# Value products in front of the key projection, and norm and gate work in front of the key rotation, in a fused attention and expert kernel on eight cores

## The chip, the cores and the metric

The kernel runs on all 8 cores of one Trainium2 chip. Each core takes 2 of the 16 sequences, and no core talks to another. The metric is the device time of the slowest core in microseconds (us). A difference of about 0.3% (0.8 us here) is what a measurement of this kernel can tell from no change.

## The reference, cut to what matters

Each sequence has 512 tokens of width 128. A macaron block is computed: half a mixture-of-experts layer, attention, half a mixture-of-experts layer, each on a layer-normed input and with a residual.

```
x = x + 0.5 * ffn(layernorm(x))      # 8 experts, top 2 by a softmax router
x = x + attn(layernorm(x))           # 16 heads of 64, rotary on 32 of the 64, causal
x = x + 0.5 * ffn(layernorm(x))
# attn
Q, K, V = x @ W_qkv ;  Q, K = rotary(Q), rotary(K)
out = softmax(mask(Q @ K.T) / 8) @ V ;  return out @ W_o
# ffn
out[t] = sum over the top-2 experts e of p[t,e] * (x[t] @ Wi[e]) @ Wo[e]
```

## The kernel before

**Tiling.** A sequence lies as 4 tiles of 128 tokens. Attention goes by head pairs: 8 pairs for each of the 2 sequences (batches), 16 rounds in all, one after the other. The first norm and expert layer of batch 0 are a prologue, the last ones of batch 1 an epilogue; everything else of the norms and experts is spread over the rounds by tables written out by hand (EXTRAS for TensorE and ScalarE, VECTOR for VectorE's norm and router work). Every engine has its own program in a fixed order, and semaphores join them; no scheduler reorders anything.

**A round on TensorE** (`body`, lines 630 to 659). The scores of a pair come in three units per head: unit 0 (`scores(b, p, 0)`, line 498, 512 columns), unit 1 (384 and 128 columns), unit 2 (256 columns). In order: scores of unit 0; transposes of the previous pair's last probabilities (line 512); the query projection of the pair after next (lines 474, 475, 478: three products of 512 columns, high and low parts of the split weights); scores of unit 1; the key projection of the pair after next (the same three lines); the value products of the previous pair (`weigh_values`, line 532: probabilities times V, 16 instructions, weights 64 columns wide); eight transposes of unit 0's probabilities; `spread_den` (line 545, the reciprocals of the softmax sums, transposed); scores of unit 2; transposes of unit 1; and, between and behind these, the extras: value projections ("V"), expert products ("Y1", "Y2", lines 386 to 388), norm transposes ("T", line 406), router logits ("L", line 416), output projections ("O", line 565). Projections, extras and `spread_den` take turns in two PSUM banks: whoever comes next waits until the unit that was last in its bank has been read (`claim`).

**A round on VectorE** (`body`, lines 1203 to 1234). Row maxima with the mask for unit 0 (line 1097); the rotation of the query (a multiply, line 1056, and a shuffle, line 1057, both out of the projection's bank); maxima of unit 1; the rotation of the key; then what VECTOR has at places "b", "c" and "d"; maxima of unit 2; extras and place "n"; `normalise` (line 1122); place "e"; `invert` (lines 1107 and 1110, the reciprocals of the softmax sums and their spread into a wide tile). At place "b" stand, in four of the rounds, `gates` ("P1" in pair 2 of batch 0, "P2" in pair 5 of batch 1: seven small instructions, lines 975 to 997), the norm statistics ("S" in pair 5 of batch 0, lines 876 to 903), and the centred tokens ("A2" in pair 1 of batch 1, line 912). "G1" (lines 940 to 966) ranks the experts at place "e" of pair 1, and `weigh_experts` (line 1013) reads expert products out of their bank.

**GpSimd** (POOL) multiplies and adds the rotated halves: for the query and for the key one multiply (line 1264) and one add (line 1270) each, behind the shuffle. In pairs 0, 1 and 2 of batch 0 it then makes low parts of weights (line 1335). At pair 5 of batch 0 it takes the root of the norm (line 1255) between the two instructions of the key, because `sum_rotated` runs its `between` there:

```
pool.wait_ge(shared_read_dve, ...)                       # the key's shuffle
pool.tensor_tensor(rot..., ALU.mult)                     # 1264
between()                                                # the norm's root, 1255
pool.tensor_tensor(rot..., ALU.add)                      # 1270
```

The normed tokens (line 918, place "n" of pair 5) wait for that root; TensorE's transposes "T" (line 406) wait for them, one by one.

Of the kernel before, what the change touches and what calls it, by code (L numbers as in the profile page):

```python
# [121 lines left out]
def before(p):  # L122
    return (0, p - 1) if p else (-1, NPAIR - 1)


def after(p, ahead):
    return (0, p + ahead) if p + ahead < NPAIR else (1, p + ahead - NPAIR)
# [63 lines left out]
def build(nc, x, w_qkv, w_o, w_r, w_i, w_out, cos_q, sin_q, cos_k, sin_k, ident_d, rank_d, mask_d, out):  # L191
    outer = ExitStack()
    with outer:
# [23 lines left out]
        with ExitStack() as st:  # L217
# [131 lines left out]
            def unit_no(pair, u, a):  # L349
                return pair * 6 + 2 * u + a  # L350
# [11 lines left out]
            def pair_no(b, shift, p):  # L362
                return (b + shift) * NPAIR + p
# [8 lines left out]
            with nc.Block() as block:  # L372

                @block.tensor
                def _(pe):
# [127 lines left out]
                    def turn_probs(b, sh, p, u, heads=(0, 1)):  # L503

                        pair = pair_no(b, sh, p)
                        for a in heads:

                            pe.wait_ge(exp_done, unit_no(pair, u, a) + 1)
                            for i in UNITS[u]:
                                for j in range(i + 1):  # L510
                                    at, to = PROB_AT[i] + j * P, SCORE_AT[i] + j * P
                                    mm = pe.transpose(unit_bank(pair, u, a)[:, to:to + P], probs[:, a, at:at + P], ident[:, :])  # L512
                            mm.then_inc(pt_ready, 1)

                    def weigh_values(b, sh, p, start=False, parts=(0, 1)):

                        k = pair_no(b, sh, p)

                        pe.wait_ge(pt_copied, unit_no(k, 1 + parts[0], 1) + 1)
                        if p in (0, NPAIR // 2):  # L520

                            pe.wait_ge(shared_read_act, shared.read["act"]("V", b, sh, QT - 1 if p == 0 else 2 * QT - 1))
                        if not start:

                            pe.wait_ge(o_done, k)
                        for j in [3, 2, 1, 0][2 * parts[0]:2 * parts[-1] + 2]:
                            if j == 1:

                                pe.wait_ge(pt_copied, unit_no(k, 2, 1) + 1)
                            for a in range(2):  # L530
                                hd = 2 * p + a
                                mm = pe.matmul(banks[a * DK:(a + 1) * DK, O_BANK, j * P:S],  # L532
                                               V[:, j, hd * DK:(hd + 1) * DK],
                                               probsT[:, a, j, j * P:S], start=(j == QT - 1), stop=(j == 0),
                                               skip_group_check=True)
                        if parts[-1]:
                            mm.then_inc(pv_ready, 1)
# [92 lines left out]
                    def body(b, first, last):  # L630
                        for p in range(NPAIR):
                            sh, pp = before(p)
                            nsh, pn = after(p, 2)
                            started, more = not (first and p == 0), not (last and nsh)

                            scores(b, p, 0)
                            if started:
                                turn_probs(b, sh, pp, 2)
                                if more:
                                    project(b, nsh, pn, ("Q",))  # L640
                                run(extras(p, "mid", first, last), b)
                            scores(b, p, 1)
                            if not started:
                                run(extras(p, "mid", first, last), b)
                            else:
                                if more:
                                    project(b, nsh, pn, ("K",))
                                weigh_values(b, sh, pp, first and p == 1)
                            turn_probs(b, 0, p, 0)
                            if started:  # L650
                                spread_den(b, sh, pp)
                            scores(b, p, 2)
                            run(extras(p, "post", first, last), b)
                            turn_probs(b, 0, p, 1, (0,))
                            run(extras(p, "end", first, last), b)
                            turn_probs(b, 0, p, 1, (1,))
                            if not started:
                                project(b, nsh, pn)
                            run(extras(p, "late", first, last), b)
# [196 lines left out]
                def _(dve):  # L856
# [194 lines left out]
                    def rotate(b, sh, p, n):  # L1051

                        r = pair_no(b, sh, p) % 3
                        o = bank_of("K" if n else "Q", b, sh, p)
                        swap = [(i + ROPE // 2) % ROPE for i in range(ROPE)]
                        dve.tensor_tensor(rot[:, r, n, :], o, tables[:, n, :], ALU.mult)  # L1056
                        dve.stream_shuffle(rot[:, r, n + 1, :], o, mask=swap).then_inc(shared_read_dve, 1)  # L1057
# [28 lines left out]
                    def maxima(b, p, u):  # L1086

                        pair = pair_no(b, 0, p)
                        for a in range(2):

                            dve.wait_ge(scores_ready, unit_no(pair, u, a) + 1)
                            if pair:

                                dve.wait_ge(pt_ready, unit_no(pair - 1, u, a) + 1)
                            for i in UNITS[u]:
                                at, cols = SCORE_AT[i], slice(PROB_AT[i], PROB_AT[i] + (i + 1) * P)
                                mx = dve.tensor_tensor_reduce(probs[:, a, cols], unit_bank(pair, u, a)[:, at:at + (i + 1) * P],  # L1097
                                                              causal[:, S - (i + 1) * P:S], -1.0, 3e38, ALU.add, ALU.min,
                                                              negmax[:, a, i:i + 1])
                            mx.then_inc(max_done, 1)  # L1100
# [64 lines left out]
                    def own(b, p, place, first, last):  # L1165

                        for unit, sh in jobs(VECTOR, p, place, first, last):
                            {"S": norm_stats, "A": norm_apply, "G": rank_experts, "P": gates}[unit[0]](unit[1:], b, sh)
# [34 lines left out]
                    def body(b, first, last):  # L1203
                        for p in range(NPAIR):
                            sh, pp = before(p)
                            nsh, pn = after(p, 2)
                            started, more = not (first and p == 0), not (last and nsh)

                            maxima(b, p, 0)
                            own(b, p, "a", first, last)  # L1210
                            if not started:
                                rotate(0, 0, 1, 0)
                            elif more:
                                rotate(b, nsh, pn, 0)
                            run(extras(p, "mid", first, last), b)
                            maxima(b, p, 1)
                            if started and more:
                                rotate(b, nsh, pn, 2)
                            own(b, p, "b", first, last)
                            own(b, p, "c", first, last)  # L1220
                            own(b, p, "d", first, last)
                            maxima(b, p, 2)
                            run(extras(p, "post", first, last), b)
                            own(b, p, "n", first, last)
                            if started:
                                normalise(b, sh, pp, first)
                            run(extras(p, "end", first, last), b)
                            own(b, p, "e", first, last)
                            invert(b, 0, p)
                            if not started:  # L1230
                                rotate(b, nsh, pn, 0)
                                rotate(b, nsh, pn, 2)
                            own(b, p, "f", first, last)
                            run(extras(p, "late", first, last), b)
# [245 lines left out]
```

## Time and profile before

| what | value |
|---|---|
| median of 3 runs | 256.62 us (255.94 to 256.71) |
| the profiled execution's own time | 256.27 us |
| its span (first to last instruction, slowest core) | 254.5 us |
| spans of the 8 cores | 252.7 to 254.5 us |
| granted TensorE clock, all cores | 0.987 to 0.993 of full speed |
| busy: PE, DVE, ACT, POOL | 93%, 73%, 62%, 49% of the span |

The span is 1.8 us under the execution's own time. Most of a round's idle time lies on engines other than PE, so a change is worth what it does to PE's order in time, or to the engine that PE waits for at that place. In the rows below a number at the start is the time from the span's start; PE's starts are measured, its ends are modelled, so a step on PE is read from one start to the next.

### The profile page before, as it was taken

The numbers are of one execution on the slowest core, as the hardware profiler recorded it, in microseconds if no ns is written. First come the engines' busy times: TensorE is split into PE (matmuls) and PEld (weight loads), VectorE is DVE, ScalarE is ACT, GpSimd is POOL, SyncE is SP. The second block draws the span as 40 slices with busy tenths as digits, with TensorE's granted clock in tenths as the row PEclk, the third lists the DMA queues.
The fourth block names the chain that finished last, engine by engine and source line by source line (L and its number), as shares of the span: only waits on it lengthen the run. The fifth ranks groups of instructions, "written<-read, shape, count | busy, mean of one in ns | idle before, by whom it ended". The sixth has DMA issues, their size and how long they took to land.

```text
span 254.5 us, 4465 instructions; the slowest of 8 cores (252.7 to 254.5 us)
## 1 busy us (share of the span) xinstructions
PE 236.0 (93%) x1418; PEld 157.8 (62%) x1418; DVE 186.4 (73%) x629; ACT 158.5 (62%) x488; POOL 125.2 (49%) x124
## 2 busy tenths in 40 slices
PE   7899987799989999989999999999999999999980
PEld 6688755466555757555766675565758556667760
DVE  3497688776997886987766649778585995753596
ACT  2257238377748365677668676778766679682733
POOL 3035449594649767856280807263543340404854
PEclk9999999999999999999999999999999999999996
DMA  6990000000000000000000000000000000000011
GB/s 99 318 331 24 0 0 1 0 3 1 0 4 0 0 3 1 1 3 0 0 3 0 1 3 1 0 3 0 0 4 0 0 3 1 1 3 0 0 41 41
DMA packets 4326, 5.69 MB, mean 22 GB/s; under 512 B 592, under 2 KB 2896, under 8 KB 4176
## 3 DMA queue, kind: packets, MB, share of 16 engines
q1 hardware_dynamic: 3744, 5.22, 7.2%
q10 hardware_dynamic: 560, 0.20, 0.3%
q8 instruction: 11, 0.18, 0.3%
q14 instruction: 11, 0.09, 0.1%
HBM read 4.89 MB, written 0.52 MB: 21 GB/s over the span
## 4 chain that ended last, share of the span: by engine, by line
PE 78%; DVE 8%; ACT 6%; POOL 3%; DMA 2%; issue 2%; SPq 0%; DVEq 0%; POOLq 0%; ACTq 0%
PE banks L498 16%; PE banks L512 14%; PE banks L532 13%; PE banks L565 6%; PE banks L393 5%; PE banks L474 4%; PE banks L386 4%; PE banks L387 3%; PE banks L388 3%; ACT probs L752 3%; PE banks L478 3%; PE banks L475 3%; DMA probsT<-in_L_ffn_Wo_dram 2%; PE banks L545 2%; ACT probsT L764 2%
## 5 line engine op out<-in xcount | busy, mean ns | idle before, releaser
L752 ACT ACTIVATE probs<-probs,negmax 128x512 f32<-128x512 f32 (+3 forms) x128 | 70.6, 556 | 24.3 <-DVE negmax L1097 24.3
L1097 DVE CUSTOM_DVE_ANT_0 probs<-banks,causal 128x512 f32<-128x512 f32 (+3 forms) x128 | 56.0, 485 | 31.0 <-PE banks L498 30.8
L764 ACT ACTIVATE probsT<-banks 128x512 f32<-128x512 f32 (+3 forms) x128 | 48.6, 435 | 31.3 <-PE banks L512 31.0
L1264 POOL TENSOR_TENSOR rot<-rot,tables 128x512 f32<-128x512 f32 x30 | 38.8, 1293 | 59.4 <-DVE rot L1057 58.2
L512 PEld LDWEIGHTS banks<-ident,probs 128*128 128x128 f32 x320 | 34.9, 141 | 29.5 <-ACT probs L752 14.1
L498 PE MATMUL banks<-rot 64*128 64x512 f32 (+3 forms) x256 | 47.2, 468 | 1.7 <-ACT probsT L764 1.7
L512 PE MATMUL banks<-ident,probs 128*128 128x128 f32 x320 | 46.5, 280 | 0.0
L1270 POOL TENSOR_TENSOR rot<-rot 128x512 f32<-128x512 f32 x30 | 38.4, 1281 | 2.4
L532 PE MATMUL banks<-probsT,V 128*64 128x128 f32 (+3 forms) x256 | 38.2, 439 | 0.4 <-ACT probsT L764 0.4
L498 PEld LDWEIGHTS banks<-rot 64*128 64x128 f32 x256 | 20.8, 185 | 18.4 <-ACT probsT L764 8.7
L752 ACT ACTIVATION_READ_ACCUMULATOR probs<-probs,negmax 128x1 f32 x128 | 24.6, 192 | 0.0
L532 PEld LDWEIGHTS banks<-probsT,V 128*64 128x64 f32 x256 | 15.9, 136 | 13.7 <-issue 10.1
L393 PE MATMUL banks<-zeros 128*128 128x512 f32 x82 | 22.5, 420 | 1.3 <-POOL zeros L1340 1.3
L1284 POOL TENSOR_TENSOR Z<-Z 128x512 f32<-128x512 f32 x8 | 10.5, 1318 | 25.8 <-DVE Z L1013 25.6
L1057 DVE STREAM_SHUFFLE rot<-banks 128x512 f32<-128x512 f32 x30 | 22.1, 736 | 0.0
L1056 DVE TENSOR_TENSOR rot<-banks,tables 128x512 f32<-128x512 f32 x30 | 20.6, 686 | 0.5 <-PE banks L478 0.5
L393 PEld LDWEIGHTS banks<-zeros 128*128 128x128 f32 x82 | 16.2, 203 | 4.8 <-POOL zeros L1340 1.3
L474 PE MATMUL banks<-xT_hi,W_hi 128*128 128x512 f32 x32 | 15.2, 475 | 0.9 <-issue 0.9
L565 PE MATMUL banks<-WoT,OT 128*128 128x128 f32 x128 | 15.7, 276 | 0.0
L565 PEld LDWEIGHTS banks<-WoT,OT 128*128 128x128 f32 x128 | 15.1, 192 | 1.0 <-issue 0.8
L386 PE MATMUL banks<-M_hi,xT_hi 128*128 128x512 f32 x32 | 13.7, 428 | 0.4 <-DVE xT_lo L932 0.4
L1335 POOL TENSOR_TENSOR W_lo<-wn,W_hi 128x512 fp32r<-128x512 f32 x6 | 7.7, 1288 | 10.6 <-DVE gate L997 8.9
(103 smaller groups left out, 340.6 us busy)
## 6 DMA issues: line engine op xcount, KB each, us to landing
wn<-in_L_attn_W_qkv_dram SPq DMA_DIRECT2D x1, 1024.0 KB, 7.9
probsT<-in_L_ffn_Wi_dram SPq DMA_DIRECT2D x2, 256.0 KB, 5.1
probsT<-in_L_ffn_Wo_dram SPq DMA_DIRECT2D x2, 256.0 KB, 5.6
wn<-in_L_attn_W_qkv_dram SPq DMA_DIRECT2D x1, 512.0 KB, 10.4
WoT<-in_L_attn_W_o_dram SPq DMA_DIRECT2D x1, 512.0 KB, 11.0
tables<-in_cos_q_dram SPq DMA_DIRECT2D x1, 256.0 KB, 8.2
tables<-in_sin_q_dram SPq DMA_DIRECT2D x1, 256.0 KB, 8.6
tables<-in_cos_k_dram SPq DMA_DIRECT2D x1, 256.0 KB, 8.7
```

Of the source, the lines that this page charges most:

```text
L386: pe.matmul(o, l_hi, r_hi, start=True, stop=False)
L393: pe.matmul(o, zeros[:, 0:P], zeros[:, :], start=True, stop=True)
L474: pe.matmul(o, W_hi[:, w, cols], xT_hi[""][:, :], start=True, stop=False)
L498: mm = pe.matmul(unit_bank(pair, u, a)[:, at:at + n], rot[OWN[a], r, 0, q], rot[OWN[a], r, 2, 0:n], start=(i == UNITS[u][0]), stop=(i == U ...
L512: mm = pe.transpose(unit_bank(pair, u, a)[:, to:to + P], probs[:, a, at:at + P], ident[:, :])
L532: mm = pe.matmul(banks[a * DK:(a + 1) * DK, O_BANK, j * P:S], V[:, j, hd * DK:(hd + 1) * DK], probsT[:, a, j, j * P:S], start=(j == QT - 1 ...
L565: mm = pe.matmul(o[:, i * P:(i + 1) * P], OT[:, p, i * P:(i + 1) * P], WoT[:, p, :], start=(p == pairs[0] and (i == 0 or last and i == QT ...
L752: ex = act.activation(probs[:, a, cols], probs[:, a, cols], ACT.Exp, scale=-1.0, bias=negmax[:, a, i:i + 1], accum_out=den[:, p % 2, i, a: ...
L764: cp = act.activation(probsT[:, a, 0:i + 1, i * P:(i + 1) * P], of.rearrange("p (j c) -> p j c", c=P), ACT.Copy)
L1097: mx = dve.tensor_tensor_reduce(probs[:, a, cols], unit_bank(pair, u, a)[:, at:at + (i + 1) * P], causal[:, S - (i + 1) * P:S], -1.0, 3e38 ...
L1264: pool.tensor_tensor(rot[:, r, n + 1, :], rot[:, r, n + 1, :], tables[:, n + 1, :], ALU.mult).then_inc(sin_done, 1)
L1270: pool.tensor_tensor(rot[:, r, n, :], rot[:, r, n, :], rot[:, r, n + 1, :], ALU.add).then_inc(qk_sum, 1)
```

## The change

Two moves. On TensorE, in the 13 rounds that have a key projection ahead (pairs 1 to 7 of batch 0, pairs 0 to 5 of batch 1), the previous pair's value products come directly behind the scores of unit 1, and the key projection behind them. On VectorE, the key's rotation comes behind places "b", "c" and "d"; that changes the order in the four rounds that have something there. The orders of ScalarE and GpSimd stay as they are.

```
                             else:
+                                weigh_values(b, sh, pp, first and p == 1)
                                 if more:
                                     project(b, nsh, pn, ("K",))
-                                weigh_values(b, sh, pp, first and p == 1)
                             turn_probs(b, 0, p, 0)
...
                             maxima(b, p, 1)
-                            if started and more:
-                                rotate(b, nsh, pn, 2)
                             own(b, p, "b", first, last)
                             own(b, p, "c", first, last)
                             own(b, p, "d", first, last)
+                            if started and more:
+                                rotate(b, nsh, pn, 2)
                             maxima(b, p, 2)
```

TensorE, pair 2 of batch 0, from the scores of unit 1 (384 and 128 columns) to `spread_den`; the other 12 rounds move alike. First before, then now:

```order
L498 MATMUL banks<-rot 128x128 x2
L474 MATMUL banks<-xT_hi,W_hi 128x512
L475 MATMUL banks<-xT_hi,W_lo 128x512
L478 MATMUL banks<-xT_lo,W_hi 128x512
L532 MATMUL banks<-probsT,V 64x128 x2
L532 MATMUL banks<-probsT,V 64x256 x2
L532 MATMUL banks<-probsT,V 64x384 x2
L532 MATMUL banks<-probsT,V 64x512 x2
L512 MATMUL banks<-ident,probs 128x128 x8
```

```order
L498 MATMUL banks<-rot 128x128 x2
L532 MATMUL banks<-probsT,V 64x128 x2
L532 MATMUL banks<-probsT,V 64x256 x2
L532 MATMUL banks<-probsT,V 64x384 x2
L532 MATMUL banks<-probsT,V 64x512 x2
L474 MATMUL banks<-xT_hi,W_hi 128x512
L475 MATMUL banks<-xT_hi,W_lo 128x512
L478 MATMUL banks<-xT_lo,W_hi 128x512
L512 MATMUL banks<-ident,probs 128x128 x8
```

The key's three products now stand between the value products and the transposes of unit 0.

VectorE, pair 5 of batch 0, between the maxima of unit 1 and those of unit 2 (the norm statistics of the next batch):

```order
-L1056 TENSOR_TENSOR rot<-banks,tables 128x512
-L1057 STREAM_SHUFFLE rot<-banks 128x512
 L876 MEMSET carrier 128x1
 L893 BN_STATS stats<-X 128x6 x4
```

```order
 L899 BN_AGGR meanvar<-stats 128x2 x4
 L903 TENSOR_SCALAR var_eps<-meanvar 128x4
+L1056 TENSOR_TENSOR rot<-banks,tables 128x512
+L1057 STREAM_SHUFFLE rot<-banks 128x512
 L1097 ISA probs,negmax<-banks,causal 128x256
```

The statistics now run first and the key's rotation last. In pair 2 of batch 0 and pair 5 of batch 1 the seven gate instructions, in pair 1 of batch 1 the four instructions of line 912 stand in the same way in front of the rotation.

## Rows read from the trace of the kernel before

**Rows 1.** The chain that ended last: shares of the span by engine.

```profile
PE 78%; DVE 8%; ACT 6%; POOL 3%; DMA 2%; issue 2%; SPq 0%; DVEq 0%; POOLq 0%; ACTq 0%
```

**Rows 2.** Timeline of PE, pair 5 of batch 0: start, us, engine, line, operation, out<-in.

```profile
103.44 1.14 PE L498 MATMUL banks<-rot 64*128 64x384 f32 x8
104.51 0.50 PE L474 MATMUL banks<-xT_hi,W_hi 128*128 128x512 f32 x1
...
105.08 0.40 PE L478 MATMUL banks<-xT_lo,W_hi 128*128 128x512 f32 x1
105.41 2.37 PE L532 MATMUL banks<-probsT,V 128*64 128x128 f32 x16
107.72 1.09 PE L512 MATMUL banks<-ident,probs 128*128 128x128 f32 x8
```

**Rows 3.** Timeline of PE: eight transposes behind expert products, pair 4 of batch 0.

```profile
97.42 0.39 PE L388 MATMUL banks<-M_hi,xT_lo 128*128 128x512 f32 x1
97.65 1.03 PE L512 MATMUL banks<-ident,probs 128*128 128x128 f32 x8
98.44 0.48 PE L386 MATMUL banks<-M_hi,xT_hi 128*128 128x512 f32 x1
```

**Rows 4.** Timeline of PE: eight transposes behind scores, pair 2 of batch 0.

```profile
70.11 1.09 PE L512 MATMUL banks<-ident,probs 128*128 128x128 f32 x8
70.95 0.47 PE L386 MATMUL banks<-M_hi,xT_hi 128*128 128x512 f32 x1
```

**Rows 5.** Timeline of PE: scores, then value products, where no key is projected (batch 1).

```profile
208.74 1.14 PE L498 MATMUL banks<-rot 64*128 64x384 f32 x8 [0.28 <-ACT probsT L764]
209.81 2.37 PE L532 MATMUL banks<-probsT,V 128*64 128x128 f32 x16
```

**Rows 6.** Timeline of DVE, pair 5 of batch 0: key rotation, end of statistics, normed tokens.

```profile
106.16 0.69 DVE L1056 TENSOR_TENSOR rot<-banks,tables 128x512 f32<-128x512 f32 x1
...
106.77 0.74 DVE L1057 STREAM_SHUFFLE rot<-banks 128x512 f32<-128x512 f32 x1
...
108.73 0.34 DVE L903 TENSOR_SCALAR var_eps<-meanvar 128x4 f32<-128x4 f32 x1
...
110.60 1.77 DVE L918 TENSOR_SCALAR xn<-X,meanvar,rstd 128x128 f32<-128x128 f32 x4
```

**Rows 7.** Timeline of POOL, pair 5 of batch 0: key multiply, root, key add.

```profile
107.77 1.28 POOL L1264 TENSOR_TENSOR rot<-rot,tables 128x512 f32<-128x512 f32 x1
109.15 1.02 POOL L1255 TENSOR_TENSOR rstd<-var_eps,minus_half 128x4 f32<-128x4 f32 x1
110.25 1.27 POOL L1270 TENSOR_TENSOR rot<-rot 128x512 f32<-128x512 f32 x1
```

**Rows 8.** Tile xn, 100 to 115 us: count, durations in ns (min/median/max), first and last start.

```profile
L918 DVE TENSOR_SCALAR xn<-X,meanvar,rstd x4: 333/334/997, 110.6 to 112.0; 128x128 f32<-128x128 f32 x4
```

**Rows 9.** Timeline of PE: scores of unit 0, pair 6 of batch 0.

```profile
112.68 1.13 PE L498 MATMUL banks<-rot 64*128 64x512 f32 x4
```

**Rows 10.** Timelines of DVE and PE, pairs 2 and 3 of batch 0.

```profile
68.40 1.30 DVE L984 TENSOR_TENSOR taken<-rank,rank_table 128x32 f32<-128x32 f32 x1
...
74.50 1.28 DVE L1013 TENSOR_TENSOR Z<-banks,gate 128x512 f32<-128x512 f32 x2
...
75.28 0.47 PE L474 MATMUL banks<-xT_hi,W_hi 128*128 128x512 f32 x1 [0.91 <-issue]
```

**Rows 11.** Timelines of PE, POOL and DVE, pair 1 of batch 0: scores, low weights, ranks.

```profile
51.68 1.14 PE L498 MATMUL banks<-rot 64*128 64x384 f32 x8
...
58.72 1.29 POOL L1335 TENSOR_TENSOR W_lo<-wn,W_hi 128x512 fp32r<-128x512 f32 x1
...
60.59 0.42 DVE L943 TENSOR_TENSOR ge<-logit 128x256 f32<-128x256 f32 x1
```

**Rows 12.** Timeline of DVE, pair 3 of batch 0: the wide copy of the reciprocals.

```profile
85.85 1.25 DVE L1110 COPY inv_wide<-inv_den 128x512 f32<-128x512 f32 x1
```

**Rows 13.** Timeline of DVE, pair 1 of batch 1: the centred tokens.

```profile
157.37 1.96 DVE L912 TENSOR_SCALAR xn<-X,meanvar 128x128 f32<-128x128 f32 x4
```

More of the change, by code:

```diff
@@ L645, in body @@
                             else:
+                                weigh_values(b, sh, pp, first and p == 1)
                                 if more:
                                     project(b, nsh, pn, ("K",))
-                                weigh_values(b, sh, pp, first and p == 1)
                             turn_probs(b, 0, p, 0)
@@ L1216, in body @@
                             maxima(b, p, 1)
-                            if started and more:
-                                rotate(b, nsh, pn, 2)
                             own(b, p, "b", first, last)
@@ L1221, in body @@
                             own(b, p, "d", first, last)
+                            if started and more:
+                                rotate(b, nsh, pn, 2)
                             maxima(b, p, 2)
```

## The prediction, as it was put on record before the changed kernel ran

> **What bounds the kernel now.** I read the chain that ended last first: PE holds 78% of it, DVE 8%, ACT 6% [rows 1]. Then PE's timeline, round by round: in most rounds each block starts where the one before it lets it, with no wait between, and the reader is to look at the step from one start to the next [rows 2]. So an order on PE costs what its steps cost, and two kinds of place can move the time: steps between unlike blocks, and the few waits that PE has for DVE. Of those, two lie near this change: the query projection of pair 3 in batch 0, which sat idle for 0.91 us until DVE had read an expert product [rows 10], and the norm transposes of pair 5, which wait for tokens that DVE writes at 110.60 [rows 6, 9]. The third view is DVE beside POOL, for instructions that last far longer than their kind: four normed tiles of one shape took 333 to 997 ns [rows 8].
>
> **Part 1: the order on PE.** From the scores of unit 1 to the key projection is 1.07 us, from its first to its third product 0.57, from there to the value products 0.33, and these take 2.31 until the transposes [rows 2]: 4.28 in all. Now the value products follow the scores. Where no key is projected that step is 1.07 too [rows 5]. From value products to a projection no row exists. I take the 2.31 that lead to the transposes; the bounds are 0.1 less and 0.1 more, the difference between a third product that is followed by value products (0.33, [rows 2]) and one followed by transposes (0.23, [rows 3]). Then 0.57 and 0.23 to the transposes: 1.07 + 2.31 + 0.57 + 0.23 = 4.18, so 0.10 is saved. The eight transposes themselves take 0.79 behind such products [rows 3] and 0.84 behind scores [rows 4]; before they stood behind value products, so 0.05 more. **0.15 us per round**, in 13 rounds. In five of them (pairs 1, 2 and 5 of batch 0, pairs 1 and 5 of batch 1) PE is held by another engine and I cost the round by itself below; 8 x 0.15 = **-1.2 us** is left.
>
> The Trainium skill, page "TensorEngine Tiling (Array Packing)", section "Key Properties", says that a change of the tiling mode drains TensorE; the rows agree, since 64-row scores, 64-column value products and full-width products cost a step more where they meet, and the new order has one meeting less. The page "TensorE: Matmul & The Clock Gate", section "Step-by-step: what each phase is for", puts a drain at 128 cycles, at 2.4 GHz an estimate of 0.05 us; by that the saving would be 8 x 0.05 = 0.4 us and the sum below 0.8 us higher. The measured step of 0.10 decides.
>
> What is later for it: the key. Counted from the scores of unit 1, its third product now starts at 1.07 + 2.31 + 0.57 = 3.95 us and ends 0.40 later [rows 2], at 4.35; its rotation on DVE lasts 1.35 (106.16 to the shuffle's end at 107.51, [rows 6]), and POOL's multiply and add follow, 1.28 and 1.27 with 0.1 between two POOL instructions [rows 7]. So POOL is at the key from about 5.8 to 8.5 us behind these scores, where it was at 4.3 to 7.1 in pair 5. DVE has its maxima of unit 1 behind it by then and waits for unit 2, whose scores come after the transposes, so in the plain rounds the rotation is covered. The pair's scores need the sums a round later, also covered. The value products being early help nobody: DVE reads them after the maxima of unit 2.
>
> **Part 2: pair 5 of batch 0.** The norm statistics end at 109.07 (108.73 + 0.34), 1.6 us behind the shuffle [rows 6]. In front of the rotation they start at 106.16 and end at 107.8, just when the key (103.44 + 4.35 = 107.8) is there; DVE loses nothing. But POOL's root stands behind its key multiply. The shuffle now ends at 107.8 + 1.35 = 109.15, the multiply runs from 109.25 to 110.5, the root from 110.6 to 111.65 (1.02). The normed tiles could start at 110.60 and start at 111.7 now. Before, the first of them lasted 0.997 until POOL's add ended (110.25 + 1.27 = 111.52), and the rest went through by 112.37 (110.60 + 1.77), three tiles in 0.77 [rows 6 to 8]. Now the root frees tiles and add in the same moment. If one tile gets through and the add then holds the port: 111.7 + 0.33 + 1.27 = 113.3, the second tile is through 0.1 later and two more take 0.5: 113.9, against 112.37, **+1.5 us**. If all four go through first: 111.7 + 0.33 + 0.77 = 112.8, +0.4. I take +1.5, because the tokens of pair 1 in batch 1, same shape, took 1.96 us for four although they had started ahead of POOL [rows 13]. PE's next scores started at 112.68, 0.3 behind the last tile [rows 9], so the delay lands on PE.
>
> The skill's page "SBUF — State Buffer", section "Who interferes with whom", speaks against this change: a VectorE instruction in a 2-port mode or with two SBUF inputs and a GpSimd instruction exclude each other for the whole instruction. The 997 ns beside 333 show it here. By that rule the pair costs +1.5; if the two shared the port, +0.4.
>
> **Part 3: pairs 1 to 3 of batch 0.** PE's 0.91 at 75.28 waits for the first expert product to be weighed on DVE from 74.50 (1.28 for two, [rows 10]). DVE is late there because three of the seven gate instructions met POOL: "taken" lasted 1.30 [rows 10]. In front of the rotation only one of them meets POOL, which then has nothing to do until the key is shuffled; DVE would be free 2 us earlier, and PE would gain its whole wait (0.91, about 1.3 with the transposes ahead of it, which start late too) and 2 x 0.15. Against it stand two meetings that the late key makes. In pair 1 the low weights follow the key's add; they started at 58.72 and were through at 60.01, ahead of the ranking at 60.59 [rows 11]. Now they start about 60.25 (51.7 + 8.5, [rows 11]) and hold the ranking, some 0.15 earlier itself, until 61.55: 0.95 us late on DVE, and so the maxima and the gates of pair 2. And in pair 2 the key's add then falls on the wide copy of the reciprocals in front of the weighing, which a meeting with POOL can stretch to 1.25 [rows 12]. Walked through with both, the gates and the rotation end at 71.25, the copy is held until 74.15, and the weighing starts at 74.45 instead of 74.50: **-0.1**. Bounds: that, and -1.6.
>
> **Part 4: batch 1.** In pair 1 the four tiles (1.96, [rows 13]) now stand in front of the rotation, which ends at about 159.7 where it was to be done before a value projection takes the key's bank: +0.4, from 0 (tiles through at once) to +0.6. In pair 5, walked through in the same way, the gates and the rotation end 0.8 earlier than the gates did, but the key's add then meets the wide copy there as well: +0.2, bounds -0.4 and +0.2.
>
> **Sum:** -1.2 + 1.5 - 0.1 + 0.4 + 0.2 = **+0.8 us**. The profiled execution took 256.27 us, so 257.1; it stands 0.35 below the median of 256.62, on which the forecast is **257.4 us** (+0.3%, just at the 0.3% that a measurement can tell). With its bounds on the sizes: 256.7 to 258.2.
>
> **Rivals.**
> - *The port does not hold DVE up as I walked it.* The place is DVE beside POOL; it decides if the ranking of pair 1 (0.19 us behind the low weights' start) and the wide copies get in first, and if all four tiles in pair 5 do. For it: margins of 0.2 to 0.8 us. Against: every row of such a meeting shows the later one held. Then -1.2 - 1.6 + 0.4 + 0 - 0.4 = -2.8: 253.8 us, faster. Chance 0.20.
> - *Only pairs 1 to 3 come out well*, pair 5 pays: 0.8 - 1.5 = -0.7, 255.9 us. For it: the root's place behind the key's multiply is fixed by the program, while the meetings in pairs 1 and 2 hang on 0.2 us and 0.8 us. Chance 0.15.
> - *The order on PE saves nothing*: the step into the projection costs 0.1 more behind value products, and the transposes' first weights are no earlier. The bound named in part 1; nothing in the rows excludes it. 0.8 + 1.2 = +2.0: 258.6 us, clearly slower. Chance 0.15.
> - *My forecast*, 0.50.
>
> **Chances.** Faster by over 0.3% (0.8 us): the first rival, a third of the second: 0.25. Slower: a bit over half of the forecast (its sizes go either way about the boundary), and the third rival: 0.43. Within 0.3%: 0.32. The range from 254.9 to 259.1 takes in all but most of the first rival and thin tails.
>
> **What would show it.** Part 1: starts on PE 1.07 from scores to value products, 2.3 to the key, 0.23 from its third product to the transposes. Part 2: line 1255 in pair 5 about 1.5 us later against the scores, one line 918 tile of over 1.2 us, and a gap in front of the norm transposes of some 2.5 us. Part 3: line 943 of pair 1 about 1.4 us long, the gates with one long instruction instead of three, line 1110 of pair 2 over 1 us, and a PE wait that is left at pair 3. I am wrong if the wait at pair 3 is gone, if the root is no later, or if PE's steps around the key add up to 4.28 as before.

## The result, and the profile after

The changed kernel took **258.58 us** in the median of seven runs, the kernel before 256.15 in the same session. One of the seven, of 284.73 us, in which four cores had a mean granted clock of 0.84 to 0.85, is left out of the comparison; the other six took 257.45 to 259.67 us, and their ratio to the kernel before is 1.0083, 95% interval [1.0061, 1.0105]. The change makes the kernel slower by 0.8%. The profiled execution took 258.18 us, its slowest core (core 6) 256.4; the forecast was 257.4, between 254.9 and 259.1.

The chain that ended last moves from PE to the others [rows 1]:

```profile
PE 71%; DVE 11%; ACT 8%; POOL 4%; issue 3%; DMA 2%; SPq 0%; DVEq 0%; POOLq 0%; ACTq 0%
```

PE's timeline on core 6, pair 5 of batch 0 and the start of pair 6, in the columns of [rows 2]; it is to be compared with [rows 2, 9]:

```profile
102.21 1.14 PE L498 MATMUL banks<-rot 64*128 64x384 f32 x8
103.27 2.37 PE L532 MATMUL banks<-probsT,V 128*64 128x128 f32 x16
105.58 0.50 PE L474 MATMUL banks<-xT_hi,W_hi 128*128 128x512 f32 x1
...
106.15 0.39 PE L478 MATMUL banks<-xT_lo,W_hi 128*128 128x512 f32 x1
106.39 1.03 PE L512 MATMUL banks<-ident,probs 128*128 128x128 f32 x8
...
108.42 1.09 PE L512 MATMUL banks<-ident,probs 128*128 128x128 f32 x8
111.90 1.15 PE L406 MATMUL banks<-ident,xn 128*128 128x128 f32 x4 [2.39 <-DVE xn L918]
112.98 2.08 PE L498 MATMUL banks<-rot 64*128 64x512 f32 x4
...
115.76 0.78 PE L474 MATMUL banks<-xT_hi,W_hi 128*128 128x512 f32 x1
```

Three things are to be seen. The steps are 1.06, 2.31, 0.57 and 0.24: 4.18 us, where they were 4.28. PE then sits idle for 2.39 us in front of the norm transposes. And behind that gap the same scores take 2.08 instead of the 1.13 of [rows 9], the first product of the query projection 0.78 instead of the 0.50 of the key's in [rows 2]. The windows of two cores show why (us; busy time and instructions of five engines; then the granted clock; then DMA):

```profile
core 4: us, PE busy (x) PEld busy (x) DVE busy (x) ACT busy (x) POOL busy (x), PEclk, DMA share, GB/s
...
113.00:119.00 6.00, 6.00 (x37) 3.00 (x36) 5.66 (x20) 3.68 (x11) 1.43 (x2) 1.00 0.01 3
...
core 6: us, PE busy (x) PEld busy (x) DVE busy (x) ACT busy (x) POOL busy (x), PEclk, DMA share, GB/s
...
113.00:119.00 6.00, 6.00 (x24) 3.20 (x25) 4.09 (x12) 2.77 (x7) 0.09 (x1) 0.57 0.01 3
```

PE is busy for all six microseconds on both, but core 6 gets through 24 instructions where core 4 gets through 37, at a granted clock of 0.57 against 1.00. In the kernel before all eight cores stood at 1.00 there; its core 7:

```profile
core 7: us, PE busy (x) PEld busy (x) DVE busy (x) ACT busy (x) POOL busy (x), PEclk, DMA share, GB/s
113.00:119.00 6.00, 6.00 (x38) 3.04 (x34) 5.96 (x21) 4.17 (x14) 2.12 (x2) 1.00 0.00 0
```

The eight cores of the changed kernel side by side, with the time from the first scores of pair 6 to those of pair 7:

| core | 4 | 3 | 1 | 5 | 7 | 0 | 2 | 6 |
|---|---|---|---|---|---|---|---|---|
| granted clock, 113 to 119 us | 1.00 | 0.81 | 0.78 | 0.77 | 0.77 | 0.75 | 0.72 | 0.57 |
| round of pair 6, us | 11.38 | 12.33 | 12.68 | 12.73 | 12.75 | 12.76 | 12.97 | 13.78 |

The round follows the clock. With the two levels of 1.00 and 0.50, a clock of 0.57 over 6 us is an estimated 5 us at the lower one, 0.72 to 0.81 some 2 to 3.5 us: core 6 lost most because it stayed low longest. The metric is the slowest core, so it takes the worst of eight.

Behind the gap stands what was forecast. POOL and DVE in pair 5 of batch 0 [rows 6, 7, 8]:

```profile
108.08 1.27 POOL L1264 TENSOR_TENSOR rot<-rot,tables 128x512 f32<-128x512 f32 x1 [1.64 <-DVE rot L1057]
109.31 1.02 POOL L1255 TENSOR_TENSOR rstd<-var_eps,minus_half 128x4 f32<-128x4 f32 x1
110.41 1.26 POOL L1270 TENSOR_TENSOR rot<-rot 128x512 f32<-128x512 f32 x1
...
110.37 2.15 DVE L918 TENSOR_SCALAR xn<-X,meanvar,rstd 128x128 f32<-128x128 f32 x4 [1.07 <-POOL rstd L1255]
...
L918 DVE TENSOR_SCALAR xn<-X,meanvar,rstd x4: 332/334/1387, 110.4 to 112.2; 128x128 f32<-128x128 f32 x4
```

POOL idles 1.64 us for the key's shuffle with the statistics already written, the root waits behind the multiply, and the tiles run beside the add: the first of them takes 1.39, until the add has ended, and the other three go at their usual 0.33.

Pairs 1 to 3 of batch 0 on POOL, DVE and PE of the same core, to be compared with [rows 10 to 12]:

```profile
59.80 1.28 POOL L1335 TENSOR_TENSOR W_lo<-wn,W_hi 128x512 fp32r<-128x512 f32 x1
...
59.98 1.39 DVE L943 TENSOR_TENSOR ge<-logit 128x256 f32<-128x256 f32 x1
...
67.58 1.19 DVE L984 TENSOR_TENSOR taken<-rank,rank_table 128x32 f32<-128x32 f32 x1
...
72.53 1.09 DVE L1110 COPY inv_wide<-inv_den 128x512 f32<-128x512 f32 x1
...
74.32 0.48 PE L474 MATMUL banks<-xT_hi,W_hi 128*128 128x512 f32 x1 [0.25 <-issue]
```

The ranking starts 0.18 behind the low weights and lasts 1.39 for 0.42; one gate instruction is long; the wide copy is held; of PE's wait of 0.91 a quarter is left.

**All rounds at once.** A round is the time from the first scores of a pair to those of the next; here the median of the eight cores in us, to about 0.01, with the spread where it is over 0.3. Rounds not shown differ by 0.05 or less between before and after, or by the plain 0.15.

| round | before | after | e1 | e3 | e4 | e5 | e9 |
|---|---|---|---|---|---|---|---|
| batch 0, pair 1 | 12.08 | 11.91 | 11.90 | 11.90 | 12.07 | 11.91 | 11.91 |
| pair 2 | 11.13 | 11.58 | 11.57 | 11.59 | 11.13 | 10.98 | 10.98 |
| pair 3 | 13.66 (one core 14.94) | 13.99 | 13.99 | 14.26 | 13.66 | 13.63 | 13.62 |
| pair 4 | 13.64 | 13.49 | 13.49 | 13.49 | 13.64 | 13.49 | 13.49 |
| pair 5 | 11.59 | 13.14 | 11.76 | 13.28 | 12.79 | 11.76 | 10.79 |
| pair 6 | 11.52 | 12.74 (11.38 to 13.78) | 11.36 | 12.45 (11.36 to 12.89) | 12.56 (11.51 to 13.12) | 11.36 | 11.43 |
| batch 1, pair 6 | 11.23 | 11.28 | 11.29 | 12.24 | 11.13 | 11.28 | 11.28 |

### The profile page after: what moved, and what is told of

Read it like the earlier page. It is cut to its first block, busy times and chain, and to the rows that moved or that the text cites. A ratio compares the mean times of both kernels' runs of the same rounds, so it can differ in the third digit from the quotient of the medians.

```text
span 256.4 us, 4465 instructions; the slowest of 8 cores (254.3 to 256.4 us)
## 1 busy us (share of the span) xinstructions
PE 237.2 (93%) x1418; PEld 160.5 (63%) x1418; DVE 187.5 (73%) x629; ACT 158.3 (62%) x488; POOL 125.2 (49%) x124
## 4 chain that ended last, share of the span: by engine, by line
PE 71%; DVE 11%; ACT 8%; POOL 4%; issue 3%; DMA 2%; SPq 0%; DVEq 0%; POOLq 0%; ACTq 0%
PE banks L498 15%; PE banks L532 12%; PE banks L512 12%; PE banks L565 6%; PE banks L393 5%; ACT probs L752 4%; PE banks L474 3%; PE banks L386 3%; PE banks L387 3%; PE banks L388 3%; PE banks L475 3%; PE banks L478 3%; ACT probsT L764 3%; DMA probsT<-in_L_ffn_Wo_dram 2%; PE banks L545 2%
## 5 line engine op out<-in xcount | busy, mean ns | idle before, releaser
L498 PE MATMUL banks<-rot 64*128 64x512 f32 (+3 forms) x256 | 48.6, 479 | 2.5 <-ACT probsT L764 2.4
L512 PEld LDWEIGHTS banks<-ident,probs 128*128 128x128 f32 x320 | 36.2, 142 | 21.4 <-issue 14.6
L474 PEld LDWEIGHTS banks<-xT_hi,W_hi 128*128 128x128 f32 x32 | 6.2, 193 | 11.2 <-issue 11.0
```

The costliest lines, as they stand in the source:

```text
L474: pe.matmul(o, W_hi[:, w, cols], xT_hi[""][:, :], start=True, stop=False)
L498: mm = pe.matmul(unit_bank(pair, u, a)[:, at:at + n], rot[OWN[a], r, 0, q], rot[OWN[a], r, 2, 0:n], start=(i == UNITS[u][0]), stop=(i == U ...
```

## The experiments

The theory after the result: the root of pair 5, queued on POOL behind a later key, makes a gap; the gap itself costs 1.5 us, and the fall of the granted clock behind it up to 2.4 more (13.78 against 11.36). The rival: the late key and its meetings with POOL cost a little everywhere, and root and clock are side shows.

### e1: the root in front of the key's multiply

```
 if started and more:
-    sum_rotated(b, nsh, pn, 2, lambda: roots(b, p, "b", first, last))
+    roots(b, p, "b", first, last)
+    sum_rotated(b, nsh, pn, 2)
```

> The changed kernel with one difference on POOL: in pair 5 of batch 0 the root of the norm is issued in front of the key's multiply, not behind it. Theory (the loss is the late root of pair 5 and the fall of TensorE's granted clock behind the gap that it leaves): the root runs at about 108 us, the gap in front of the norm transposes shrinks from 2.4 us to about 1 us or less, the granted clock in pair 6 stays at 1.00 on all cores, and the time is 254.3 to 255.8 us, faster than before by 0.3 to 1.8 us. Rival (the loss is spread over meetings of DVE and POOL at the late key, the root is a small part): about 258, as the changed kernel.

Measured: 255.54 us, ratio to before 0.9968 [0.9952, 0.9985]. The granted clock is 1.00 on all eight cores, the round of pair 5 is back to 11.76, that of pair 6 at 11.36. POOL and PE of its core 7:

```profile
107.38 1.02 POOL L1255 TENSOR_TENSOR rstd<-var_eps,minus_half 128x4 f32<-128x4 f32 x1 [0.18 <-DVE var_eps L903]
108.84 1.28 POOL L1264 TENSOR_TENSOR rot<-rot,tables 128x512 f32<-128x512 f32 x1 [0.45 <-DVE rot L1057]
...
110.46 0.30 PE L406 MATMUL banks<-ident,xn 128*128 128x128 f32 x1 [0.19 <-DVE xn L918]
111.60 0.85 PE L406 MATMUL banks<-ident,xn 128*128 128x128 f32 x3 [0.84 <-DVE xn L918]
112.38 1.13 PE L498 MATMUL banks<-rot 64*128 64x512 f32 x4
```

The root is done before the shuffle is, so it costs the key nothing. With the root in front the whole net loss of the changed kernel is gone, so the rival falls as its main cause; what meetings of the late key cost beside it, e5 shows. Two waits of 0.19 and 0.84 do not move the clock.

### e2: the gap filled, the root as late as in the change

```
 if kind[0] == "T":
-    turn(kind[1:], b, sh)
+    turn(kind[1:], b, sh, 9 if kind == "T" else 0)    # nine products of zeros into the bank ahead
```

> The changed kernel with nine products of zeros on PE (9 x 0.23 = 2.1 us) in front of the norm transposes of pair 5, in the gap in which PE waits for the tokens; they are overwritten. The root stays late. Theory (gap and clock are two separate losses): the wait of the next scores stays, they start at about 113.0 as in the changed kernel, but the granted clock from 113 to 119 us is 1.00 on all cores, the scores of pair 6 go at their usual steps, and the time is 256.0 to 256.6, 2 us below the changed kernel and level with the kernel before. Rival (the clock is a mere companion, or falls all the same): 258.0 to 258.6.

Measured: 257.10 us, ratio to before 1.0022 [1.0000, 1.0045]. That is 0.6% under the changed kernel's ratio, some 1.6 us; in absolute time it lies 0.5 above what was expected, in a session in which the kernel before ran at 256.52. PE of core 4, and a window of core 6:

```profile
110.16 2.34 PE L393 MATMUL banks<-zeros 128*128 128x512 f32 x9
112.74 1.10 PE L406 MATMUL banks<-ident,xn 128*128 128x128 f32 x4 [0.24 <-DVE xn L918]
113.77 1.13 PE L498 MATMUL banks<-rot 64*128 64x512 f32 x4
```

```profile
core 6: us, PE busy (x) PEld busy (x) DVE busy (x) ACT busy (x) POOL busy (x), PEclk, DMA share, GB/s
...
113.00:119.00 6.00, 6.00 (x37) 3.09 (x38) 5.11 (x19) 4.16 (x13) 1.98 (x2) 1.00 0.00 0
```

The round of pair 5 stays at 13.02, so the wait is all there; the clock is 1.00 on all eight cores, and the round of pair 6 is 11.37. Products that compute nothing win back what the clock took, and nothing else.

### e3 and e4: each half of the change alone

e3 is the kernel before with TensorE's move only, e4 with VectorE's move only (one hunk of the change each).

> The kernel before with TensorE's half of the change alone: value products in front of the key projection, while VectorE still rotates the key ahead of the norm and gate work. Theory: each plain round is 0.15 shorter (1.2 in all), but in pair 5 the norm statistics stand behind a rotation that ends 1.65 later, so the root is later by 1.7 or more, the gap on PE is at least as long as in the changed kernel and the clock falls; the gates of pairs 1 to 3 start later too: 258.5 to 260.5. Rival (the late key as such costs nothing, VectorE's order is what hurts): 255 to 255.5.

Measured: e3 260.39 us, ratio 1.0151 [1.0126, 1.0176].

> The kernel before with VectorE's half of the change alone: norm and gate work in front of the key rotation, while TensorE still projects the key ahead of the value products. Theory: no 0.15 per round; the statistics of pair 5 end before the key's shuffle, and the root still stands behind the key's multiply on POOL, which comes about 1.6 later than before because the statistics go first; the gap and the fall of the clock remain in part: 257.0 to 259.5. Rival (the root is late only when the key is projected late): 255.5 to 256.5.

Measured: e4 258.38 us, ratio 1.0083 [1.0051, 1.0115].

Both are slower, and both have the long rounds of pair 5 (13.28 and 12.79) and the clock below 1.00 in pair 6, on six and on five cores. The root comes 7.26 and 6.91 us behind the scores of unit 1, where it came 5.7 behind them in the kernel before. So it is late by either half: by TensorE's because the key itself is later (and the statistics wait behind its rotation), by VectorE's because the statistics go first and push the key's shuffle back. The two halves separate the rest. The 0.15 of the plain rounds comes with TensorE's half alone (pair 4: 13.49 against 13.64), and so does the loss in pairs 2 and 3 (11.59 and 14.26); with VectorE's half alone those rounds are as before. VectorE's half takes back 0.27 of pair 3 and the 1.0 us that e3 loses in pair 6 of batch 1, whose cause was not looked for. So the second half of the change is worth having with the first; alone it differs from the kernel before only in pairs 5 and 6 of batch 0, the root's place, and by 0.1 for the better in pair 6 of batch 1.

### e5 and e6: the low weights earlier on POOL

e5 is e1 with this; e6 moves the low weights of pair 2 as well, into pair 1 behind its wide copy:

```
 roots(b, p, "b", first, last)
+if first and p == 1:
+    lower_weights(4)             # was behind the key's sums
 sum_rotated(b, nsh, pn, 2)
```

> As e1 (root of pair 5 in front of the key's multiply), and the low weights that pair 1 makes on POOL stand in front of its key sums, in the 1.6 us in which POOL waits for the key. Theory (the rounds from pair 2 to 4, 11.57 and 13.99 us in e1 against 11.13 and 13.66 on seven cores of before, are longer because these low weights, behind the later key, hold the ranking for 1 us): the ranking of pair 1 takes 0.42, the round of pair 2 falls to 11.0, that of pair 3 to 13.5 to 14.0, and the time to 254.5 to 255.2. Rival (the rounds are longer because of the late key itself): the ranking may be short, but the rounds stay, and the time is 255.5 as in e1.

Measured: e5 254.29 us, ratio 0.9912 [0.9891, 0.9934], 0.2 under what was expected. POOL and DVE of its core 5:

```profile
56.36 1.28 POOL L1335 TENSOR_TENSOR W_lo<-wn,W_hi 128x512 fp32r<-128x512 f32 x1
57.84 1.27 POOL L1264 TENSOR_TENSOR rot<-rot,tables 128x512 f32<-128x512 f32 x1 [0.20 <-DVE rot L1057]
...
60.79 0.41 DVE L943 TENSOR_TENSOR ge<-logit 128x256 f32<-128x256 f32 x1
```

The low weights fit into time in which POOL had waited, the ranking takes 0.41, and the rounds of pairs 2 and 3 are 10.98 and 13.63. The 0.45 and 0.33 that the change cost there came from that one meeting.

> As e5, and the low weights that pair 2 makes are made in pair 1, behind its wide copy of the reciprocals, where POOL idles for 5 us. Theory: POOL is free of them when pair 2's wide copy and the expert weighing of pair 3 run, the wait for the weighing (0.25 us) is gone, the round of pair 3 takes 13.5, and the time is 254.0 to 254.8. Rival (they hold nobody there): no difference from e5.

Measured: e6 254.53 us, ratio 0.9924 [0.9904, 0.9943]; the round of pair 3 is 13.57. The time lies in the range that was expected, but there is no difference from e5, as the rival had it: in e5 already the query projection of pair 3 had no wait left. The second set held nobody who was waited for.

### e7 and e8: was the wait at pair 3 typical?

e7 is the kernel before with only the low weights of pair 2 moved; e8 is the kernel before once more.

> The kernel before unchanged, for a second profiled execution: is the wait at pair 3 that the prediction read on the slowest core (a round of 14.93 us) common to the cores? Theory: it is one core's chance, the rounds of pair 3 are 13.66 on at least six cores. Rival: 14.9 on most.

In e8 six cores have a round of pair 3 of 13.66 and two of 14.94. In the first execution it was one core, core 7, and it was the slowest, whose rows the page shows. Two rows of DVE and one of POOL on core 7, and the same two of DVE on core 0, of the kernel before:

```profile
69.73 1.31 DVE L992 TENSOR_TENSOR chosen<-expo,taken 128x32 f32<-128x32 f32 x1
71.15 1.27 DVE L997 TENSOR_TENSOR gate<-chosen,inv_scaled 128x32 f32<-128x32 f32 x1
...
71.08 1.29 POOL L1335 TENSOR_TENSOR W_lo<-wn,W_hi 128x512 fp32r<-128x512 f32 x1
...
69.48 0.19 DVE L992 TENSOR_TENSOR chosen<-expo,taken 128x32 f32<-128x32 f32 x1
69.78 1.07 DVE L997 TENSOR_TENSOR gate<-chosen,inv_scaled 128x32 f32<-128x32 f32 x1
```

On core 0 "chosen" slips in between two POOL instructions, on core 7 it does not, and "gate" is held by one POOL instruction more, the low weights.

> The kernel before, with only the low weights of pair 2 moved into pair 1 as in e6. Theory (the wait at pair 3 that the prediction built on, 0.91 us, comes from low weights that meet a third gate instruction, on some cores of some executions): the round of pair 3 is 13.66 on all eight cores, none at 14.9, and the time is 255.3 to 256.0, at or a little below before. Rival (the wait belongs to the order of before): a core at 14.9 remains in about as many executions, the time is that of before.

Measured: e7 255.78 us, ratio 0.9968 [0.9954, 0.9982]. No core is at 14.9; three are at 13.91, which was not expected. On these three "chosen" was held (1.31) and "gate" was not (0.19), as no low weights stood behind the key's add. So the wait at pair 3 did come from the low weights, and on some cores only. e5, in the same session, is 1.5 us below e7; but e7 moves another set of low weights than e5, and no run moves e5's set in the kernel before. That it would gain nothing there is argued, not shown: with the set where it is, the ranking takes 0.42 [rows 11].

### e9: the key's add behind the tiles

e9 is e5, with POOL's key add of pair 5 waiting until the four tiles are written:

```
-sum_rotated(b, nsh, pn, 2)
+sum_rotated(b, nsh, pn, 2, lambda: pool.wait_ge(xn_done, norms("T", 1, 0) * QT))     # pair 5 only
```

> As e5, and in pair 5 of batch 0 POOL's key add waits until the four normed tiles are written, so that it can't come between them. Theory (what is left of the pair's cost is the meeting of the tiles with the key sums: 2.1 us for four tiles, 0.84 us of wait in front of the second transpose): the tiles take 1.1 to 1.3, the round of pair 5 goes from 11.77 to 10.8 to 11.1, and the time from 254.3 to 253.3 to 253.9. Rival (the add, now later, holds the wide copy of pair 5 and gives it back): the round falls, the next grows, 254.3.

Measured: 253.51 us, ratio 0.9883 [0.9857, 0.9909], the fastest version of the study. POOL and DVE of its core 3:

```profile
110.15 1.27 POOL L1270 TENSOR_TENSOR rot<-rot 128x512 f32<-128x512 f32 x1 [1.04 <-DVE xn L918]
...
108.96 1.11 DVE L918 TENSOR_SCALAR xn<-X,meanvar,rstd 128x128 f32<-128x128 f32 x4
...
110.81 0.89 DVE L1110 COPY inv_wide<-inv_den 128x512 f32<-128x512 f32 x1
```

Four tiles take 1.11 instead of 2.10 (e1), and the round of pair 5 is 10.79. The add now falls on the wide copy (0.89 for 0.43), as the rival had it, but that gives back 0.07 in the next round, not the 0.97 that pair 5 gains.

### e10: a gap without a late root

e10 is e5, but the first norm transpose waits for the fourth tile; root, tiles and POOL stay.

```
-pe.wait_ge(xn_done, (norms("T" + w, b, sh) - 1) * QT + i + 1)
+pe.wait_ge(xn_done, (norms("T" + w, b, sh) - 1) * QT + (QT if w == "" else i + 1))
```

> As e5, but TensorE's first norm transpose of pair 5 waits for the fourth tile, not for the first, so that one gap of about 2.0 us stands where two of 0.2 and 0.84 stood; root, tiles and POOL are as in e5. Theory (a gap of that length on TensorE is enough for its granted clock to fall): the round of pair 5 takes 12.5, the granted clock falls in pair 6 on most cores and their round of pair 6 takes 0.5 to 2 us more than 11.37, and the time is 255.5 to 257.2. Rival (the clock falls for another reason that the late root brings): the round of pair 6 stays 11.37 on all cores, the time is 255.0.

Measured: 256.60 us, ratio 1.0013 [0.9993, 1.0032]. The round of pair 5 is 12.15, 0.39 more than in e5 and less than expected. In the profiled execution the clock fell on two cores, 0 and 3, whose round of pair 6 took 12.96 and 12.91; on the other six it stayed at 1.00 and 11.37. PE of core 0 and a window of cores 0 and 1:

```profile
110.15 0.63 PE L406 MATMUL banks<-ident,xn 128*128 128x128 f32 x4 [1.93 <-DVE xn L918]
110.71 1.80 PE L498 MATMUL banks<-rot 64*128 64x512 f32 x4
```

```profile
core 0: us, PE busy (x) PEld busy (x) DVE busy (x) ACT busy (x) POOL busy (x), PEclk, DMA share, GB/s
112.00:114.00 2.00, 2.00 (x8) 1.47 (x7) 1.51 (x5) 0.80 (x3) 0.00 (x0) 0.50 0.03 8
...
core 1: us, PE busy (x) PEld busy (x) DVE busy (x) ACT busy (x) POOL busy (x), PEclk, DMA share, GB/s
112.00:114.00 2.00, 2.00 (x13) 1.37 (x13) 2.00 (x6) 1.44 (x5) 0.00 (x0) 1.00 0.03 8
```

The fall does not need the late root; a gap on PE brings it. "On most cores" did not hold in this execution, the fastest of the twelve (255.02 us); over the whole run one to five cores of each of the twelve have a mean granted clock of 0.988 or less, and none in e5's six. The slowest of eight cores decides, and the median of 256.60 is 2.3 above e5, of which the wait itself is 0.4.

## Why the prediction was right or wrong

**Part 1, the order on PE: right in size.** The steps came out as worked out (4.18 us), the eight transposes behind them went from 0.92 to 0.87 in pair 5, and six rounds of the eight shrank by 0.13 to 0.16, that of pair 6 seen in e1, where the clock does not hide it. Two did not: pair 3 of batch 0, taken up by part 3, and pair 2 of batch 1 (10.20 to 10.17), whose reason is open.

**Part 2, pair 5: right in the main, and it stopped one step short.** The root came later behind the key's multiply and the round grew by 1.55 (forecast +1.5); e1 takes 1.4 of it back by the root's place on POOL alone. In the walk the second tile was held by the add; in the trace it was the first, and the four took 2.15 against the 2.2 walked. (POOL's key work in pair 5 before ended 8.1 us behind the scores, 111.52 - 103.44 [rows 7], not 7.1: that figure left out the root. Nothing hangs on it.) The step that failed is the price of the delay: "so the delay lands on PE" counted the gap by its length. What the gap did to the work behind it was left out: the granted clock fell to the lower level (0.50 in the window of e10, 1.2 GHz) and the round of pair 6 grew by up to 2.3 us, more than the 1.55 by which the gap lengthened its own round. No term and no rival had it. e2 shows that the clock and not the wait took this part.

**Part 3, pairs 1 to 3: the meetings right, the size and the baseline wrong.** The ranking was held as walked through (1.39), the wide copy was held (1.09), and the 0.91 shrank. Between slowest cores (core 7 before, core 6 after) the three rounds gained 0.64, where 0.25 was forecast (0.1, and 0.15 for pair 3 by part 1). But [rows 10] came from the slowest core of one execution, and seven cores had no such wait: there the three rounds went from 36.87 to 37.48, a loss of 0.6. The prediction took one core's chance for the kernel's habit. e5 shows that the loss was the low weights' meeting with the ranking, which the prediction had named.

The Trainium skill, page "SBUF — State Buffer", section "Who interferes with whom", states that a VectorE instruction with two SBUF inputs and a GpSimd instruction that reads SBUF contend, and that issue order decides who blocks. The runs agree: the ranking takes 0.41 when it meets nobody and 1.39 when POOL is 0.18 ahead.

**Part 4, batch 1: too high.** Pair 1 came out at +0.01 (12.52 to 12.53) instead of +0.4, and pairs 5 and 6 together at -0.1 instead of +0.2.

**The sum: in the range by luck.** On the slowest cores, from the first scores of pair 0 to those of the last pair, the time went from 183.78 to 186.16: +2.4, against +0.8 forecast. Core 6 lost 2.4 to the clock in pair 6 (13.78 against the 11.36 of e1), so the terms that were foreseen came to nothing instead of +0.8. They were 0.8 too high and the unforeseen one 2.4 too low, and so the median landed inside the range, with a change three times the forecast one. It landed on the figure of the third rival too (258.6), whose mechanism is refuted: the order on PE saves what it should, in the steps of the changed kernel and in the rounds of e5 and e9.

## What to carry to other kernels

When a producer is moved later, look on every engine's queue for short work that stands behind it and that somebody waits for: one 1 us instruction in front of another turned this change from 0.8% slower to 0.3% faster, and two more of the kind from there to 1.2% faster. Price a new gap on TensorE with the slower clock that may follow it on the worst core, and if the gap can't be removed, fill it. Before building on a wait, look whether the other cores have it.

## What the runs showed of the hardware

A single idle stretch of about 2 to 2.5 us on TensorE, behind steady work, was followed by the lower clock on some cores and not on others, in one profiled execution of each kernel: on seven of eight in the changed kernel (2.39 us on core 6), on six in e3 (2.54), five in e4 (2.04) and two in e10 (1.93), and on none in e1 (0.19 and 0.84). Cores with the same program and the same gap differ; what picks them is open. Filled with products of zeros the gap left the clock at 1.00 on all eight.

Where VectorE and GpSimd meet, a VectorE instruction may slip through between two GpSimd ones or not: on cores 7 and 0 of the kernel before, "chosen" starts in the same 0.01 us as POOL's key add, and it took 1.31 us on the one and 0.19 on the other. Two executions of that kernel had one and two cores out of eight that were 1.28 us slower in one round for it.
